# Fewer gathers in flight, a reordered ScalarE turn and means folded into TensorE in a four-part GNN kernel

### Which function is being tuned?

```python
x = layernorm(x + gat(x))      # 4 layers: softmax over the edges of a target, weighted sum, layer norm
x = layernorm(x + relation(x)) # 3 layers, each:
    msg = relu(h_in[src] + relv[rel])
    red = segment_sum(msg, dst) / max(cnt, 1)
    new = red @ W.T + b
    h   = new if first else h_prev + new
    # the next layer's h_in is relu(layer_norm(h)); after the third, layer_norm(h)
x = layernorm(x + sage(x))     # 3 layers: h @ Ws.T + mean(h[src]) @ Wn.T + b
x = layernorm(x + path(x))     # tensor-product messages and a gated sum
```

### What was edited?

There are three parts. The ring of open indirect transfers in the first network goes from eight, drained together, to three, each waiting for the one three before it. ScalarE's `deviation2` moves to the head of its turn in the last slot pass. In the relation passes the one-over-count factor moves into the matmul that turns the gathered rows: its square right-hand operand is the diagonal of shares instead of the identity, the one-hot kinds are multiplied by the shares when they are written, ScalarE's `means` goes away, and VectorE's `mix` reads the product from PSUM. VectorE gets `next_bias` in the first two relation passes in place of `bias` in the last two, and the building of the share squares moves from the first sage pass into the first relation pass. In the third relation pass the rings of `y`, `agT`, `oh`, `nrm` and `res` are two instead of four, and its two stores come two turns earlier in the list.

```diff
@@ -30,7 +30,7 @@
 R_DST, R_SRC, R_TYPE, R_SH, R_LEN, R_TE = 0, 1, 2, 4, 8, 24
 MUL = 32
 PEEL = 10
-RING = 8
+RING = 3
 
 
 class Chain:
...
@@ -425,11 +425,11 @@
                         self.soft(l)
                         self.slots(l)
             self.same = keep("same_run", [P, ND], U8)
+            self.shares = keep("share_squares", [P, K, P])
             with ExitStack() as relation:
                 self.constants(relation)
                 for l in range(3):
                     self.run(f"r{l}", lambda q: RelSlots(self, q, l))
-            self.shares = keep("share_squares", [P, K, P])
             half = self.NBLK // 2
             for l in range(3):
                 self.run(f"s{l}", lambda q: SageSlots(self, q, l), *([] if l == 2 else [lambda q: PlainEnd(self, q, l * half, half)]))
...
@@ -931,7 +931,7 @@
                     st.run(v.scalar_tensor_tensor(fill[:, 1, g, :], self.carry01[:, g, :], fcol[:, g:g + 1], fill[:, 1, g, :], ALU.mult, ALU.add))
                 v.sem_inc(fr, 1)
                 for n in range(8):
-                    last = v.tensor_scalar(kind[:, n, :, :], mine[:, :, :, R_TYPE], float(n), None, ALU.is_equal)
+                    last = v.scalar_tensor_tensor(kind[:, n, :, :], mine[:, :, :, R_TYPE], float(n), fill[:, 1], ALU.is_equal, ALU.mult)
                 last.then_inc(ohr, 1)
                 v.wait_ge(ft, 3)
                 v.tensor_copy(terms[:, 1, 0:2, :].rearrange("p l c -> p (l c)"), pf[0][:, 0:2 * K])
...
@@ -1382,7 +1381,7 @@
                     act.activation(sd2[:, b.s4, :], ss2[:, b.s4, :], ACT.Sqrt, bias=self.eps_c[:, 0:1]).then_inc(s2, 1)
 
                 core = [(deviation, 6), (square, 4), (own, 0)]
-                times(act, core + ([(deviation2, 9), (square2, 8)] if end else [(scaled, 6), (heads, 7)]), KG)
+                times(act, [(deviation2, 9)] + core + [(square2, 8)] if end else core + [(scaled, 6), (heads, 7)], KG)
 
             @block.vector
             def _(v):
...
@@ -1571,10 +1570,12 @@
     def __init__(self, kn, q, l):
         self.kn, self.l, self.last = kn, l, l == 2
         self.G = q.sb("G", [P, 4, KT, D])
-        self.oh = q.sb("oh", [8, 4, BLOCK])
+        self.Y = 2 if self.last else 4
+        self.oh = q.sb("oh", [8, self.Y, BLOCK])
         self.mT = q.sb("mT", [P, 2, BLOCK])
-        self.agT = q.sb("agT", [P, 4, BLOCK])
-        self.y = q.sb("y", [P, 4, KT, D])
+        self.agT = q.sb("agT", [P, self.Y, BLOCK])
+        self.y = q.sb("y", [P, self.Y, KT, D])
+        self.yb = q.sb("yb", [P, 4, KT, D]) if l < 2 else None
         self.prev = q.sb("prev", [P, 4, KT, D]) if l else None
         self.junk = q.sb("junk", [P, KT, D])
         self.ss, self.sd, self.rr = (q.sb(n, [P, 4, KT]) for n in ("ss", "sd", "rr"))
...
@@ -1618,8 +1619,8 @@
             sp.dma_start(self.parts[0]["xx"][:, b.s4], kn.slot_at(kn.n0, kn.NP, b.n)).then_inc(self.parts[1][b.s4], 16)
 
         def store_y(b):
-            done(sp, self.ym, b)
-            sp.dma_start(kn.slot_at(kn.ry[l], 0, b.n), self.y[:, b.s4]).then_inc(self.ystored[b.s4], 16)
+            done(sp, self.yn, b)
+            sp.dma_start(kn.slot_at(kn.ry[l], 0, b.n), self.yb[:, b.s4]).then_inc(self.ystored[b.s4], 16)
 
         def store(b):
             done(sp, self.um, b)
...
@@ -1632,9 +1633,9 @@
 
         def store_rows(b):
             done(sp, self.rk, b)
-            sp.dma_start(kn.slot_at(kn.st[0], kn.NP, b.n), self.res[:, b.s4]).then_inc(self.rstored[b.s4], 16)
-
-        return ([(load, 0)] + ([(load_prev, 2)] if l else []) + ([(load_x, 5), (store_nT, 13), (store_rows, 14)] if self.last else
+            sp.dma_start(kn.slot_at(kn.st[0], kn.NP, b.n), self.res[:, b.s2]).then_inc(self.rstored[b.s4], 16)
+
+        return ([(load, 0)] + ([(load_prev, 2)] if l else []) + ([(load_x, 5), (store_nT, 11), (store_rows, 12)] if self.last else
                                                                [(store_y, 8), (store, 10)]))
 
     def stores_landed(self, sp):
...
@@ -1660,24 +1661,27 @@
             landed(pe, self.ohin, b)
             landed(pe, self.gin, b, 0, 16 * KT)
             done(pe, self.mtk, b, 2)
+            if l == 0:
+                done(pe, self.shd, b)
             pt = self.pt[b.s2]
-            pe.matmul(pt[:, :], kn.relv[:, l, :], self.oh[:, b.s4, :], start=True, stop=False)
-            for k in range(KT):
-                mm = pe.matmul(pt[:, k * P:(k + 1) * P], self.G[:, b.s4, k, :], kn.ident[:, :], start=False, stop=(k == KT - 1))
+            pe.matmul(pt[:, :], kn.relv[:, l, :], self.oh[:, b.m % self.Y, :], start=True, stop=False)
+            for k in range(KT):
+                share = kn.shares[:, bass.ds(b.n * KT + k, 1), :].rearrange("p o n -> p (o n)")
+                mm = pe.matmul(pt[:, k * P:(k + 1) * P], self.G[:, b.s4, k, :], share, start=False, stop=(k == KT - 1))
             mm.then_inc(self.mtm, 1)
 
         def product(b):
             done(pe, self.scn, b)
-            done(pe, self.scd, b, 2)
-            for k in range(KT):
-                mm = pe.matmul(self.pw[b.s2][:, k * P:(k + 1) * P], self.agT[:, b.s4, k * P:(k + 1) * P], kn.Wr[:, l, :], start=True, stop=True)
+            done(pe, self.ym, b, 2)
+            for k in range(KT):
+                mm = pe.matmul(self.pw[b.s2][:, k * P:(k + 1) * P], self.agT[:, b.m % self.Y, k * P:(k + 1) * P], kn.Wr[:, l, :], start=True, stop=True)
             mm.then_inc(self.wm, 1)
 
         def turn(b):
             done(pe, self.nm, b)
             done(pe, self.ntk, b, 1)
             for k in range(KT):
-                mm = pe.transpose(self.pn[:, k * P:(k + 1) * P], self.nrm[:, b.s4, k, :], kn.ident[:, :])
+                mm = pe.transpose(self.pn[:, k * P:(k + 1) * P], self.nrm[:, b.s2, k, :], kn.ident[:, :])
             mm.then_inc(self.ntr, 1)
 
         def rows(b):
...
@@ -1697,24 +1701,12 @@
             done(act, self.scn, b, 2)
             act.activation(self.mT[:, b.s2, :], self.pt[b.s2][:, :], ACT.Relu).then_inc(self.mtk, 1)
 
-        def means(b):
-            done(act, self.wm, b)
-            done(act, self.sq, b, 4)
-            if self.last:
-                done(act, self.gr, b, 4)
-            else:
-                landed(act, self.ystored, b, 4)
-                done(act, self.un, b, 4)
-            for k in range(KT):
-                last = act.activation(self.y[:, b.s4, k, :], self.pw[b.s2][:, k * P:(k + 1) * P], ACT.Copy, scale=kn.shareD[:, bass.ds(b.n * KT + k, 1)])
-            last.then_inc(self.scd, 1)
-
         def square(b):
             done(act, self.ym, b)
             done(act, self.sdm, b, 4)
             done(act, self.sq, b, 1)
             for k in range(KT):
-                last = act.activation(self.junk[:, k, :], self.y[:, b.s4, k, :], ACT.Square, scale=D ** -0.5, accum_out=self.ss[:, b.s4, k:k + 1])
+                last = act.activation(self.junk[:, k, :], self.y[:, b.m % self.Y, k, :], ACT.Square, scale=D ** -0.5, accum_out=self.ss[:, b.s4, k:k + 1])
             last.then_inc(self.sq, 1)
 
         def deviation(b):
...
@@ -1735,12 +1727,13 @@
 
         def keep_rows(b):
             done(act, self.rm, b)
-            landed(act, self.rstored, b, 4)
-            act.activation(self.res[:, b.s4].rearrange("p k d -> p (k d)"), self.pr[:, :], ACT.Copy).then_inc(self.rk, 1)
+            if not isinstance(b.n, int) or b.n >= 2:
+                act.wait_ge(self.rstored[(b.m + 2) % 4], (b.i + (b.m - 2) // 4 + 1) * 16)
+            act.activation(self.res[:, b.s2].rearrange("p k d -> p (k d)"), self.pr[:, :], ACT.Copy).then_inc(self.rk, 1)
 
         if self.last:
-            return [(deviation, 5), (means, 3), (self.e["deviation2"](act), 7), (keep_turned, 9), (square, 4), (keep_rows, 10), (norm, 8), (relu, 1)]
-        return [(deviation, 5), (means, 3), (square, 4), (relu, 1)]
+            return [(deviation, 5), (self.e["deviation2"](act), 7), (keep_turned, 9), (square, 4), (keep_rows, 10), (norm, 8), (relu, 1)]
+        return [(deviation, 5), (square, 4), (relu, 1)]
 
     def vector(self, v):
         kn, l = self.kn, self.l
...
@@ -1748,18 +1741,29 @@
         def run_sums(b):
             done(v, self.mtk, b)
             done(v, self.scn, b, 1)
-            done(v, self.wm, b, 4)
-            run_scan(v, kn, b, self.agT[:, b.s4, :], self.agT[:, (b.m - 1) % 4, BLOCK - 1:BLOCK], self.mT[:, b.s2, :]).then_inc(self.scn, 1)
-
-        def bias(b):
-            landed(v, self.pin, b)
-            v.tensor_tensor(self.prev[:, b.s4], self.prev[:, b.s4], spread(kn.br[:, l, :], KT), ALU.add).then_inc(self.pb, 1)
+            done(v, self.wm, b, self.Y)
+            run_scan(v, kn, b, self.agT[:, b.m % self.Y, :], self.agT[:, (b.m - 1) % self.Y, BLOCK - 1:BLOCK], self.mT[:, b.s2, :]).then_inc(self.scn, 1)
+
+        def spread_shares(b):
+            c = bass.ds(b.n * KT, KT)
+            v.tensor_tensor(kn.shares[:, c, :], spread(kn.ident[:, :], KT), fan(kn.shareD[:, c], P), ALU.mult).then_inc(self.shd, 1)
 
         def mix(b):
```

(58 more changed lines are left out.)

### Where does the old version spend its time?

One profiled execution on the slowest core, in us unless ns is written; L12 is line 12 of the kernel. 1 busy time (PEld: TensorE's weight loads), 2 busy tenths in 40 slices (PEclk: granted clock), 3 DMA queues, 4 the chain that ended last, 5 costly groups with the idle time before them and its releaser, 6 DMA issues. The chain is left out here.

```text
span 6137.3 us, 104950 instructions
## 1 busy us (share of the span) xinstructions
PE 4164.2 (68%) x23663; PEld 3411.4 (56%) x23663; DVE 3820.5 (62%) x10843; ACT 3328.2 (54%) x11867; POOL 2867.0 (47%) x2759
## 2 busy tenths in 40 slices
PE   5555666776676676756676878777587686865555
PEld 5454656666455544744565555556466565754554
DVE  3554655688667765876565656677577464644555
ACT  2113554567666665865543544467577574543454
POOL 0555556500660363056002767665364664645665
PEclk8787887889888887988655666677799898977777
DMA  9777885555774665576443445545487685661111
GB/s 163 195 230 248 285 269 158 174 165 156 215 219 152 182 214 184 151 212 209 150 122 112 130 132 167 173 153 166 141 270 261 216 270 194 204 156 42 56 57 51
DMA packets 918273, 1074.23 MB, mean 175 GB/s; under 512 B 202779, under 2 KB 565065, under 8 KB 917106
## 3 DMA queue, kind: packets, MB, share of 16 engines
q1 hardware_dynamic: 763570, 890.24, 44.8%
q0 software_dynamic: 90944, 180.06, 11.6%
q10 hardware_dynamic: 63556, 1.81, 1.3%
HBM read 509.54 MB, written 566.14 MB: 175 GB/s over the span
## 5 line engine op out<-in xcount | busy, mean ns | idle before, releaser
L2319 POOL DMA_INDIRECT H<-gat_rows,src_i x784 | 803.9, 1025 | 1248.8 <-POOLq L79 775.3
L1864 POOL DMA_INDIRECT s_G<-sage_rows,src_i x588 | 600.9, 1022 | 521.3 <-PE s_t L1877 207.5
L1653 POOL DMA_INDIRECT r_G<-rel_rows,idx x392 | 441.4, 1126 | 254.2 <-issue 132.3
L2508 PE MATMUL p_M<-Wg,p_hT 128*128 128x132 f32 x2352 | 390.7, 318 | 196.3 <-DVE p_res L2565 132.3
L2508 PEld LDWEIGHTS p_M<-Wg,p_hT 128*128 128x128 f32 x2352 | 347.4, 224 | 236.7 <-issue 203.6
L2565 DVE SCALAR_TENSOR_TENSOR p_res<-p_M,p_rr,cg 128x132 f32<-128x132 f32 x1176 | 334.7, 347 | 220.7 <-DMA gat_rows<-early_mapv,x_mput 192.3
L2538 ACT ACTIVATE p_hT<-p_T 128x512 f32<-128x512 f32 x294 | 173.5, 590 | 317.7 <-DMA x_x<-in_x 172.9
L2647 PEld LDWEIGHTS p_pl_p<-Wn,p_pl_h 128*128 128x128 f32 x1568 | 228.8, 217 | 184.2 <-issue 108.3
L1322 PE MATMUL d_S<-ones,d_sqT 128*128 128x1 f32 x1568 | 248.7, 280 | 121.1 <-DVE d_ve L1409 121.1
L1322 PEld LDWEIGHTS d_S<-ones,d_sqT 128*128 128x128 f32 x1568 | 241.8, 235 | 153.2 <-issue 121.7
L1673 PE MATMUL r_w<-Wr,r_agT 128*128 128x128 f32 x1176 | 242.8, 375 | 117.6 <-issue 58.4
(11 more groups left out here) (469 smaller groups left out, 12838.6 us busy)
## 6 DMA issues: line engine op xcount, KB each, us to landing
gat_rows<-p_res SPq DMA_DIRECT2D x294, 264.0 KB
sage_rows<-p_pl_s SPq DMA_DIRECT2D x294, 256.0 KB
gat_rows<-x_row SPq DMA_DIRECT2D x98, 536.0 KB
gat_rows<-d_res SPq DMA_DIRECT2D x147, 264.0 KB
d_hs<-gat_rows SPq DMA_DIRECT2D x147, 256.0 KB
s_hT<-sage_slots_t SPq DMA_DIRECT2D x147, 256.0 KB
slot_rows<-H SPq DMA_DIRECT2D x49, 544.0 KB
x_x<-in_x SPq DMA_DIRECT2D x98, 256.0 KB
```

The lines of the kernel that those rows point to most:

```text
L1653: pool.indirect_dma_start(self.G[:, g % 4, k, :], None, table, bass.IndirectOffsetOnAxis(index[:, c:c + 1], 0), bounds_check=bound, oob_is ...
L1864: pool.indirect_dma_start(self.G[:, g % 4, k, :], None, kn.st[self.l], bass.IndirectOffsetOnAxis(kn.idx[:, c:c + 1], 0), bounds_check=boun ...
L2319: pool.indirect_dma_start(kn.H[:, c, 0:width], None, table, bass.IndirectOffsetOnAxis(index[:, c:c + 1], 0), bounds_check=bound, oob_is_er ...
L2508: mm = pe.matmul(self.pM[self.bank(b, j)][:, k // 2, (k % 2) * TW:(k % 2 + 1) * TW], self.hT[l][:, b.s2, k * P:(k + 1) * P], kn.Wg[:, l, : ...
```

### What were the times without the change?

| What | Value |
|---|---|
| Median time of three runs | 6165.52 us |
| The profiled execution, its own time | 6139.08 us |
| The span that its profile shows | 6137.3 us |
| PE, DVE, ACT, POOL busy, share of the span | 68%, 62%, 54%, 47% |
| Stretch 3050 to 3100 us (last slot pass): PE, DVE, ACT busy of 50 us | 37.34, 31.54, 26.29 |
| Stretch 3450 to 3500 us (first relation pass): PE, DVE, ACT, POOL busy of 50 us | 41.03, 32.02, 24.48, 36.75 |
| Stretch 4100 to 4150 us (third relation pass): PE, DVE, ACT, POOL busy of 50 us | 40.92, 38.95, 36.43, 29.98 |
| Stretch 1600 to 1650 us (gathers beside dense rows): PE, DVE, ACT, POOL busy of 50 us | 35.55, 33.03, 31.42, 32.77 |
| Gathers of the first relation pass in 3450 to 3500 us | 34 |

### What was expected?

The prediction gave three stages each its own limit, the last slot pass bound by a circle of VectorE and ScalarE waits, not by an engine. Savings of 70 + 35 + 10 + 45 = 160 us gave 6005 us, range 5910 to 6100.

### Did it help?

New time over old: 1.0615, so slower.

The changed kernel takes 6586.63 us, the median of ten runs (6514.87 to 6718.27), against 6156.47 us before. The ratio is 1.0615, with a 95% interval of 1.0589 to 1.0642, some 380 us; it leaves out disturbed runs, five of the changed kernel's ten, which its median includes. The profiled execution took 6564.92 us, and its trace spans 6563.1 us.

A forecast was written before the change was run, and what follows sets the result against it.

The forecast's parts named there:

- The mechanism of the ring: Four gather passes: with three rolling transfers most of the gathers' 261.8 us of GpSimd drains goes, counted as 45 us gained.
- The way that was named for a slower kernel: Gathers: third-last transfer not landed, each of 784 waits 0.4 us more, 310 us, time about 6360 us; chance of slower 0.06.
- The slot pass: Last slot pass: deviation2 at the head of ScalarE's turn cuts 6.5 to about 5.1 us over 49 blocks, saving 70 us.
- the next limit: Last slot pass: after VectorE's wait goes, TensorE comes next, at about 4.9 us of a 6.5 us turn.
- The relation passes: Third relation pass gains 35 us, 0.7 us a block, as ScalarE loses the means; the first two gain about 10 us together.
- counted as hidden: First two relation passes: GpSimd is nearly the limit in the first, so the added VectorE work costs no time.

### Why was the prediction wrong?

The forecast was 6005 us, faster, and the kernel took 1.0615 times as long as before, some 380 us more. The mechanism of the ring was read from GpSimd's side alone.

**The main cause.** With gathers issued one behind the other, every 1.3 us, TensorE's matmuls signal their ends so late that the engines that wait for them nearly stop, and TensorE with them. In the changed kernel one matmul signalled every 2.8 us beside the gathers, and TensorE worked 4.87 of 50 us, against 35.55 before, so the dense rows ran after the gathers instead of beside them; the four gather passes grew by 100, 148, 134 and 141 us, 523 us together. Putting back the eight-then-drain ring alone gave 6056.63 us, 0.9857 times the kernel before (0.9818 to 0.9897). Keeping the rolling ring and adding 2.2 us of index fills after every eight gathers gave 5994.84 us. Letting eight transfers stay open instead of three, still rolling, gave 6728.44 us, with the gather passes as long as with three; its map scatter, then without waits too, made the rest. Cutting the gathered rows of the last three layers to a tenth of their bytes gave 6561.41 us, beside 6564.92 us of the changed kernel's profiled execution. The drains had been worth their time, because held-up signals came in them: in the kernel before, twelve matmuls that had been worked out signalled within 0.18 us of one drain.

**The step that failed.** The prediction counted the drains as 261.8 us of GpSimd's time lost, took the dense rows' overlap with the gathers as it was, and put 45 us down as gain, since the dense rows "end at about the same time and share the DMA engines". The drain time did fall, to 16.6 us, but in place of 45 us gained the gather passes lost 523 us. DMA bandwidth was not what the dense rows and the gathers vied for, and their overlap depended on the drains. The trace of the kernel before had the sign of it, in the first gather pass, first beside the gathers and then in 50 us after they ended:

```profile
950.00:1000.00 50.00, 33.73 (x192) 31.16 (x192) 25.93 (x88) 22.74 (x85) 31.83 (x32) 0.77 0.53 158
1200.00:1250.00 50.00, 48.96 (x392) 44.11 (x391) 49.88 (x182) 46.87 (x175) 0.00 (x0) 1.00 0.73 234
```

TensorE (the first figures after the length of the stretch) made 192 matmul instructions beside the gathers and 392 after them, with the DMA share at 0.53 and 0.73. Something other than DMA bandwidth held the dense rows, and only while GpSimd gathered.

**The way that was named for a slower kernel.** It was that the third-last transfer would not have landed in time, 0.4 us more wait for each gather. That did not happen: 16.6 us of waits in 784 gathers. The loss came by the opposite way, because GpSimd waited so little.

**The slot pass was right in mechanism and undersized.** Moving deviation2 to the head of ScalarE's turn was put at 70 us and gave 98.5 us (314.5 to 216.0 us). TensorE was taken as the next limit, with 4.9 us a turn. Those matmuls had run at a granted clock of 0.50, the level of 1.2 GHz, while TensorE waited in every turn; with the wait gone the stretches show 0.77 to 0.81, a mix of 1.2 and 2.4 GHz, and one kind of matmul in the turn took 340 ns instead of 438. The turn came down to 4.2 us, and VectorE at 49.28 of 50 us is the limit.

**The relation passes were oversized.** The forecast was 45 us, 35 of them in the third pass and 10 in the first two, and the three passes went from 1054.8 to 1052.7 us; in the four experiments, with the same relation code, they took 1030.8 to 1049.8 us. In the two traces the third pass became 12 us shorter (423.0 to 411.1 us from its first gather) and the first 12 us longer (316.7 to 328.5 us from its first gather to the next pass's). Two things go with the missing gain; neither was tried alone. In the third pass ScalarE's wait for the turned rows' store grew from 52.5 to 73.8 us in 250 us. In the first pass, where VectorE's added work had been counted as hidden, gathers took 1302 ns instead of 1101 ns on average (3800 to 4000 us after, 3400 to 3600 us before), and from the first to the last of its 196 gathers it took 304.3 instead of 288.2 us. The Trainium skill, SBUF — State Buffer, section "Who interferes with whom", says that a VectorE instruction with two SBUF inputs contends with a GpSimd instruction that reads SBUF. Whether a gather, which takes its row numbers from SBUF, counts as such an instruction is not said there. The longer gathers beside the added two-input instructions would fit, but no run here isolates it.

**What stays open.** By which path the gathers hold up TensorE's signals is not shown. Every time on record is of an execution whose span and granted clock were recorded too, so whether the recording of the instructions takes part in it is not shown either. The Trainium skill, SBUF — State Buffer, says in its section "SBUF: two separate sides" that TensorE's ports wait for no other engine. Late signals of matmuls that had been worked out, as in the kernel before, say nothing against that for the ports; but the 2.8 us a matmul beside unbroken gathers shows that the sentence cannot be read as "gathers cost TensorE nothing". It is also open whether a break is needed or only a lower rate. In the first relation pass of the changed kernel GpSimd made no longer pause than 0.3 us. These are the waits that the profile gives for it from 3800 to 4030 us (us in all, times, the longest):

```profile
POOL r_G L1654 <- issue: 43.3, 142, 0.3
POOL r_G L1654 <- PE r_t L1670: 1.2, 4, 0.3
```

Yet TensorE worked 37.60 to 42.74 of 50 us there. The gathers were stretched to 1302 ns, where those of the starved passes took 1006 ns on average, so 31 to 33 GpSimd instructions fell into 50 us instead of 38 or 39. That speaks for the rate; gathers slowed down evenly, without a break, were not tried in the first network.

### What carries over to other kernels?

A wait on an engine off the critical path may be what lets another engine run: before taking it away, compare how fast the neighbours go inside and outside those waits. Where indirect transfers run beside TensorE work, try a break of some 2 us after every eight or so, which other GpSimd work can fill; here that gave 5994.84 us, against 6564.92 us in the profiled execution without a break. In the last three gather passes it did no better than draining every eight, which gave 6056.63 us with the map scatter drained as well. When TensorE looks idle and no releaser is named, look for the time of its signals and not for the modelled ends. Several parts changed together should be timed one by one, since here one part lost 523 us in its passes and another gained 98.5 us.

### What did the runs show of the hardware that was not expected?

- While GpSimd issued an indirect transfer of 1.0 us every 1.3 us, TensorE signalled the end of one matmul every 2.8 us: 22.40 us for eight of 128 columns, 5.60 us for two of 512. With a tenth of the bytes (0.71 instead of 7.67 MB in 150 us) and with eight transfers open instead of three it was 33.60 us for twelve, the same.
- In the kernel before, twelve matmuls that had started during a run of gathers signalled within 0.18 us in the drain after it: their signals were late, not their work.
- GpSimd doing other work of 2.2 us after every eight gathers was enough to bring TensorE back to 37 to 38 us of 50, though that work waits for no landing.
- Scatters did the same: with eight open and rolling, the pass with the 16-byte map scatter took 504.5 us, and TensorE worked 2.98 to 10.51 of 50 us beside it (200 to 450 us); with three open, where GpSimd still waited 79.8 us for landings, the pass took 319.2 us, and with drains of eight 346.2 us in the kernel before.
- Gathers were longer beside more VectorE work; no run isolates the cause. In the first relation pass, before and after (count, busy us, mean ns, idle before):

```profile
L1653 POOL DMA_INDIRECT r_G<-n_rows,src_i x135 | 148.6, 1101 | 52.0 <-issue 38.4 <-DMA d_xx<-slot_rows 9.8 <-PE r_t L1666 3.8
```

```profile
L1654 POOL DMA_INDIRECT r_G<-n_rows,src_i x126 | 164.1, 1302 | 38.4 <-issue 37.8 <-PE r_t L1670 0.6
```
